# First attention: the causal mask added by VectorE to the scores, instead of by a TensorE matmul with an identity

**Trace summary.** One profiled execution on the slowest core, in us unless ns is written; L12 is line 12 of the kernel. 1 busy time (PEld: TensorE's weight loads), 2 busy tenths in 40 slices (PEclk: granted clock), 3 DMA queues, 4 the chain that ended last, 5 costly groups with the idle time before them and its releaser, 6 DMA issues. The chain is left out here.

```text
span 1758.3 us, 30956 instructions
## 1 busy us (share of the span) xinstructions
PE 1581.4 (90%) x10819; PEld 1350.8 (77%) x10819; DVE 884.0 (50%) x1556; ACT 676.5 (38%) x1396; POOL 753.2 (43%) x563
## 2 busy tenths in 40 slices
PE   4999999996999999977699999999996799989987
PEld 4899999986889999975567676666765578877766
DVE  5444444435888864357344444444443522266735
ACT  3455555555666643322022332333322311133354
POOL 3444444436776721022445656565564300022223
PEclk9999999998999999975789999999999699999988
DMA  5234334454455410025114244433222500022001
GB/s 204 67 133 132 133 132 133 133 186 156 144 181 181 144 38 1 1 89 201 34 28 112 40 114 111 111 76 77 43 40 31 161 0 1 0 56 54 2 1 48
DMA packets 96689, 155.07 MB, mean 88 GB/s; under 512 B 18449, under 2 KB 68226, under 8 KB 95518
## 3 DMA queue, kind: packets, MB, share of 16 engines
q1 hardware_dynamic: 82910, 134.48, 22.3%
q0 software_dynamic: 13632, 18.62, 6.6%
HBM read 111.98 MB, written 41.09 MB: 87 GB/s over the span
## 5 line engine op out<-in xcount | busy, mean ns | idle before, releaser
L1503 DVE TENSOR_SCALAR x_ga<-bank 128x512 f32<-128x512 f32 x71 | 49.1, 692 | 270.8 <-PE bank L726 270.8
L1442 POOL TENSOR_TENSOR x_af<-x_gu,x_sg 128x512 f32<-128x512 f32 x71 | 90.6, 1276 | 170.4 <-DVE x_gu L1516 157.7
L1447 POOL DMA_INDIRECT m_sums<-x_y,m_ids x71 | 113.2, 1595 | 40.0 <-issue 17.7
L724 PE MATMUL bank<-ring,x_hi 128*128 x284 | 129.2, 455 | 0.0
L913 DVE TENSOR_TENSOR hl<-hf,hh 128x256 fp32r<-128x256 f32 x152 | 126.0, 829 | 0.2 <-ACT hh L882 0.2
L1470 ACT ACTIVATE x_hi<-bank 128x256 fp32r<-128x256 f32 x71 | 27.2, 384 | 253.2 <-PE bank L1399 253.2
L379 POOL TENSOR_TENSOR e_lo<-e_raw,e_hi 128x512 fp32r<-128x512 f32 x48 | 60.5, 1288 | 145.2 <-ACT e_hi L599 145.2
L947 DVE TENSOR_TENSOR hf<-bank,ge 128x256 f32<-128x256 f32 x152 | 64.0, 421 | 105.9 <-ACT ge L889 104.2
L889 ACT ACTIVATE ge<-bank 128x256 f32<-128x256 f32 x152 | 58.2, 383 | 151.8 <-PE bank L726 151.6
L726 PE MATMUL bank<-ring,x_lo 128*128 x284 | 114.1, 402 | 0.0
L725 PE MATMUL bank<-ring,x_hi 128*128 x284 | 113.7, 400 | 0.0
(11 more groups left out here) (381 smaller groups left out, 4838.9 us busy)
## 6 DMA issues: line engine op xcount, KB each, us to landing
ring<-m_split SPq DMA_DIRECT2D x8, 3072.0 KB
m_split<-e_hi SPq DMA_DIRECT2D x48, 256.0 KB, 3.4
m_split<-e_lo SPq DMA_DIRECT2D x48, 256.0 KB, 3.7
w0s<-in_c_Wi SPq DMA_DIRECT2D x11, 1024.0 KB, 7.1
w1s<-in_c_Wi SPq DMA_DIRECT2D x11, 1024.0 KB, 7.2
w2s<-in_c_Wo SPq DMA_DIRECT2D x11, 1024.0 KB, 5.7
wsub<-in_c_wT SPq DMA_DIRECT2D x32, 256.0 KB, 3.3
e_raw<-in_m_guT SPq DMA_DIRECT2D x32, 256.0 KB, 4.2
```

The costliest lines, as they stand in the source:

```text
L724: pe.matmul(out, w[0], x[0], start=start, stop=False)
L1442: pool.tensor_tensor(af[b % 2][:, :], gu[b % 2][:, :], sg[b % 2][:, :], ALU.mult).then_inc(x_a, 1)
L1447: pool.indirect_dma_start(scr[3], bass.IndirectOffsetOnAxis(ap=ids[:, b:b + 1], axis=0), y[b % 2][:, :], None, bounds_check=N + P - 1, com ...
L1503: dve.tensor_scalar(ga[b % 2][:, :], banks[2 * (b % 2)][:, :], LIMIT, None, ALU.min)
```

**Starting point.**

| what | value |
|---|---|
| time, median of 3 runs | 1758.57 us (1756.89 to 1759.16) |
| the profiled execution | 1760.11 us, span 1758.3 us |
| mean granted TensorE clock | 0.941 of full speed |
| TensorE matmuls busy | 1581.4 us, 90% of the span |
| VectorE busy | 884.0 us, 50% |
| ScalarE busy | 676.5 us, 38% |
| GpSimd busy | 753.2 us, 43% |
| transposes and products of the first attention | about the first 402 us of the span |

**Task.**

```python
y = einsum('bnh,boh->bno', x, weight[id]) + bias[id]           # 256 -> 256, weights by sequence
q, k, v = split(y @ wqkv)                                       # 16 heads of 64
q, k = rope(q), rope(k);  q = q / sqrt(64)
logits = einsum('bqhd,bkhd->bhqk', q, k)
causal = where(tril(ones((s, s))), 0.0, -1e10)
probs = softmax(logits + causal)
x = x + einsum('bhqk,bkhd->bqhd', probs, v).reshape(...) @ wo
```

**Change tried.** The matmuls with the identity, the two tiles `ident_r` and `mask_r`, and the two ScalarE copies that filled them are gone. VectorE first adds the mask to the finished scores, from PSUM into `sc`, then takes the maximum from `sc`, and subtracts it in `sc`. The score banks are given back to TensorE after the addition (`a_masked`) and no longer after the subtraction.

```diff
                 def condition(p):
...
-                    wait(pe, a_s, 2 * (p - 2) + 1)
+                    wait(pe, a_masked, 2 * (p - 2) + 1)
...
                 def scores(p):
-                    if p == 0:
-                        pe.wait_ge(a_const, 2)
                     for j in range(2):
                         if j == 0 and on(p + 1):
                             pe.wait_ge(a_yt, p + 2)
-                        wait(pe, a_s, 2 * (p - 1) + j + 1)
-                        pe.matmul(banks[4 + j][:, :], ident_r[:, :], mask_r[:, :, :], start=True, stop=False)
-                    for j in range(2):
+                        wait(pe, a_masked, 2 * (p - 1) + j + 1)
                         pe.wait_ge(a_tq, 4 * p + j + 3)
                         for t in range(4):
                             for s in range(2):
                                 mm = pe.matmul(banks[4 + j][half(s), t * P:(t + 1) * P], qT[:, 4 * j + t, half(s)],
-                                               kpad[:, 4 * j + t, :, half(s)], start=False, stop=t == 3)
+                                               kpad[:, 4 * j + t, :, half(s)], start=True, stop=True)
...
                 act.wait_ge(a_small, 96)
-                act.activation(ident_r[:, :], ident[:, :], ACT.Copy).then_inc(a_const, 1)
-                act.activation(mask_r[:, :, :], bcast(mask[:, :], 1, 8), ACT.Copy).then_inc(a_const, 1)
...
                 def softmax(p, j):
                     dve.wait_ge(a_s_ready, 2 * p + j + 1)
                     at = banks[4 + j][:, :].rearrange("p (h n) -> p h n", n=S)
-                    dve.tensor_reduce(mx[:, j, :], at, AX.X, ALU.max).then_inc(a_mx, 1)
+                    wait(dve, a_exp, 2 * (p - 1) + j + 1)
+                    dve.tensor_tensor(sc[:, j, :, :], at, bcast(mask[:, :], 1, 8), ALU.add).then_inc(a_masked, 1)
+                    dve.wait_ge(a_masked, 2 * p + j + 1)
+                    dve.tensor_reduce(mx[:, j, :], sc[:, j, :, :], AX.X, ALU.max).then_inc(a_mx, 1)
                     dve.wait_ge(a_mx, 2 * p + j + 1)
-                    wait(dve, a_exp, 2 * (p - 1) + j + 1)
-                    dve.tensor_tensor(sc[:, j, :, :], at, bcast(mx[:, j, :], 2, S), ALU.subtract).then_inc(a_s, 1)
+                    dve.tensor_tensor(sc[:, j, :, :], sc[:, j, :, :], bcast(mx[:, j, :], 2, S), ALU.subtract).then_inc(a_s, 1)
```

More of the change, by code:

```diff
@@ L196, in attention0 @@
         kpad = sb("kpad", [P, HEADS // 2, 2, P])
-        ident_r = sb("ident_r", [P, P], F32R)
-        mask_r = sb("mask_r", [P, 8, S], F32R)
         sc = sb("sc", [P, 2, 8, S])
@@ L240, in attention0 @@
             "a_zeroed", "a_tables", "a_bias_ready", "a_bias_copied", "a_routed", "a_slots_found"))
-        a_const, a_cond, a_yt = (sem(n) for n in ("a_mask_rounded", "a_cond_ready", "a_y_lo"))
+        a_masked, a_cond, a_yt = (sem(n) for n in ("a_s_masked", "a_cond_ready", "a_y_lo"))
         a_qk_ready, a_rope, a_add, a_v_ready, a_v = (sem(n) for n in (
```

**Outcome.** The edit hardly moved the run time (+0.38%).

The changed kernel takes 1765.07 us (median of 14 runs, 1760.44 to 1769.05), the kernel before 1758.46 us (14 runs, 1753.93 to 1761.31): 6.6 us more, a ratio of 1.0038 with a 95% interval from 1.0027 to 1.0049. The forecast was 1753.0 us and faster.

A forecast was written before the change was run, and what follows sets the result against it. TensorE was taken to bound the first attention: 0.4 us net per pair over 15 pairs gives 6 us, the last pair returns 1 to 2, the first gains about 1; 5.5 us less, 1753.0 us, range 1748.0 to 1760.0.

The forecast's parts named there:

- That TensorE bounds the stretch: First attention, steady stretch: TensorE is busy without a gap, VectorE less than half the time; shortening TensorE's stream shortens the step.
- 0.64 us per pair: First attention: removing the two mask matmuls saves 0.64 us per pair, 10.2 us over 16 pairs if nothing replaces them.
- slowed beside GpSimd: Softmax subtraction with both inputs in SBUF, during GpSimd's split of weights: one and a half delays, 1.0 us per pair.
- The spare time: Between GpSimd's product and the transposes 2.26 us are spare; less 0.64 us and 1.4 us for additions, about 0.2 us remain.
- The 0.25 us forecast: Loss per pair counted for the overdrawn spare time ahead of the transposes, assuming partial overlap.
- an overdraft of up to 0.8 us: The slowed subtraction would overdraw the spare time ahead of the transposes by some 0.3 to 0.8 us per pair.
- the net gain per pair: First attention: 0.64 less 0.25 gives 0.4 us per pair, times 15 pairs 6 us.
- The last pair: End of the first attention: its softmax is covered by nothing, so it gives back 1 to 2 us.
- The two copies on ScalarE at the start: Kernel start: the removed copies lie beside loads and count for nothing.
- the first pair: Start of the first attention, at a lower clock: gains about 1 us.
- The strongest way to the other side: Subtractions and maxima slowed fully: VectorE's chain +3.4 us per pair, TensorE waits 1.2, kernel near 1768 us; slower over 0.2%: 0.11.

**Why the prediction was wrong.**

The main cause of the measured 6.6 us lies outside the changed stage, and the forecast's sum had no term for it. Dropping 32 mask matmuls with their weight loads shortens TensorE's instruction stream by 48 entries net, and the 16 KB instruction fetches of the later program, one per 256 entries, fall elsewhere. After the change two of them start inside the 3 MB loads that bring new experts into the ring of weights, over 550 us behind the changed code. At the one followed step by step an accumulating store then lands 0.7 us later, ScalarE and then TensorE wait, and the pause of 1.49 us (0.79 us before) is followed by 1.2 GHz for some us: two blocks take 9.2 and 7.6 us where 6.9 and 6.7 us stood. Left without those loads, the two kernels differ by 1.1 us (1758.54 and 1759.65 us); with them by 6.6 us, and by 7.7 us when both were timed again on another chip. In nine profiles all 13 loads inside which such a packet starts (3.5 to 9.9 us behind their issue) are followed by a block of 7.4 us or more, and none of the other 32. With 36 small matmuls added at the start, 144 entries, the packets moved, and the stalls left their blocks and stood behind three other loads, again those with a packet. That it is TensorE's stream is shown from both sides: leaving out the mask matmuls and nothing else moved the packet at the first load from 0.3 to 5.3 us behind its issue, where the whole change has it at 5.4 us; 32 more VectorE instructions moved it by 0.6 us and gave no stall. That the packet itself delays the transfers is the reading of these runs; no run took away a fetch alone, and how it does so is open.

The smaller part of the 6.6 us, 1 to 2 us, is the first attention, where the forecast was a gain of 5.5 us:

- That TensorE bounds the stretch, and that its shortening shortens the step, was right. The mask matmuls were put at 0.64 us per pair, the distance from their start to that of the scores; leaving them out with nothing in their place saved 0.52 us (22.31 to 21.79 us).
- That the subtraction, now with both inputs in SBUF, would be slowed beside GpSimd was right, and so was its size: put at 1.0 us per pair, it is 1.1 us, nearly all at one subtraction (1.79 us instead of 0.69 us). With the sum kept in PSUM it vanished, and the full 0.52 us per pair came back.
- The spare time was booked wrongly. The forecast took the vanished 0.64 us from the 2.26 us that the chain to the transposes had to spare and found 0.2 us left behind the additions. But the mask matmuls stand ahead of the scores, and the chain starts with the scores: with the mask matmuls left out, the transposes still start 11.94 us after the scores (11.93 us before). With the two additions and no slowing 0.79 us stayed spare. The chain grew by 2.55 us, 0.29 us over its 2.26 us, and TensorE reached the transposes 0.34 us later and lost 0.39 us per pair in all. The 0.25 us forecast came near it by luck: an overdraft of up to 0.8 us, too large by the wrong booking, was cut down "since the overlap will be partial", which nothing had shown.
- The step that failed in the steady stretch is thus the net gain per pair: 0.52 less 0.39 us is 0.13 us and not 0.4 us, 1.7 us over 14 pairs and not 6 us.
- The last pair was put at 1 to 2 us given back; its softmax grew by 2.47 us, and the slower TensorE behind it added some 0.7 us more up to the output product.
- The two copies on ScalarE at the start were said to count for nothing. They carried the load of ScalarE's table: without them it stood behind the first linear map, and the way from there to the first projection took 8.33 us instead of 7.02 us. One tiny copy at the start of the changed kernel brought it back to 7.02 us and the stage's end forward by 1.4 us. The 1.1 us that the first pair gains without its mask matmuls, forecast as about 1 us, went into this.
- The strongest way to the other side that was named, a subtraction slowed twice and the maxima too, did not happen: the maxima take 0.69 us as before, and the first attention ends 1.2 us later only. The time came out near that rival's 1768 us for another reason. Its 1.2 us of waiting is 3.4 us less the whole 2.26 us of spare time, without the 0.64 us that the main sum had taken off.

**What to carry to other kernels.**

Take the spare time of a chain over the stretch from where it starts to where it ends, and subtract only work that lies inside this stretch; here the removed matmuls lay ahead of it. Slack of 0.8 us was none once one operation got two SBUF inputs beside a busy GpSimd (1.1 us); left reading PSUM, the same step was not slowed. Before removing "free" instructions at the head of a kernel, look what rides on them, such as a table load. And when a change moves less time in its own stage than in the whole, compare the traces by landmarks stage by stage and repeat the profile: a removed instruction can move the instruction fetches of a stage far behind it into a large load, which no plan of that stage shows.

**What the runs showed of the hardware that was not expected.**

- A 16 KB instruction packet that starts inside a 3 MB load goes with a stalled block in 13 of 13 cases, and with a load that ends 10.8 to 11.9 us after its issue instead of 9.8 to 10.2 us in 11 of them; at one, an accumulating store landed after 8.8 us instead of 8.1 us. The Trainium skill, "Runtime: NRT & Kernel Launch", Instruction fetch mechanics, states that streams are refilled in blocks of 16 KiB (256 instructions) and that the cost is mostly hidden; the trace agrees in size and count (93 packets, 1.52 MB, 257 entries of TensorE's queue between two of them, the median), and the fetch is hidden from the engine that needs it as far as the profile shows, but not from the transfers beside it.
- A pause of TensorE of 0.79 us left the granted clock at full speed, one of 1.49 us was followed by 1.2 GHz, and one of 1.44 us, in the changed kernel with the tiny ScalarE copy at its start, was not.
- The subtraction slowed by GpSimd takes 1.79 us at its worst, 2.6 times its 0.69 us, while GpSimd's three operations grow by 0.43 us together.
